# First thresholds spread by matrix products, and the feature parts of the first superblock divided between ScalarE and VectorE

## The chip, the cores and the metric

One core of a Trainium2 chip. The time is device microseconds of one execution; the number given for a kernel is the median of its runs. The engines work side by side, each through its own list of instructions, and wait for each other on semaphores: TensorE (PE), VectorE (DVE), ScalarE (ACT), GpSimd (POOL) and SyncE (SP, which here only issues DMA transfers).

## The reference, cut to what matters

4096 nodes with 128 features, a dense 0/1 adjacency matrix of 4096 x 4096, one graph attention layer and behind it a feed-forward layer with eight experts of which each token takes two. The change lies in the attention layer:

```
x = layernorm(x)
e   = leaky_relu(x @ a[:F] + (x @ a[F:]).T, 0.2)
U   = softmax(where(adj > 0, e, -9e15), axis=1)
prop_u = U @ x
rowsum = sum(U * 0.5 * U, axis=1)
feat = shrink(mix of x + prop_u - x * rowsum)
pu  = U @ feat
out = mix of feat, pu, rowsum and h0
```

The score of a row and a column is a sum of one number each, and leaky_relu has two branches. So exp of it is a product of a row's factor and a column's factor, with one pair of factors for positive scores and another for negative ones. Which pair applies to an edge is a comparison: column score above the negated row score, which is the row's threshold.

## The kernel before

**Work and stages.** The 4096 columns (neighbours) lie in 32 tiles of 128 and are taken in 16 pairs of tiles. The 4096 rows (nodes) lie in eight superblocks of 512. A prologue normalizes x, turns it, computes the two scores of each node, and the factors. Then pass one goes through the eight superblocks with 16 pairs in each; pass two does the same again with the new features, from codes that pass one left in SBUF, while the routing of tokens and experts runs between; the last experts come at the end.

**A pair in pass one.** ScalarE makes signs of a chunk of the adjacency matrix (two instructions, lines 666 and 667, once per two pairs); TensorE turns them (line 1579, in `turn`). VectorE compares the column scores with the thresholds of the superblock's rows (`levels`, line 975, two instructions of 512 columns), joins both to a code (`codes`, line 984), and makes from the code the mask of the negative branch (`negative_masks`, line 994, two). ScalarE makes that of the positive branch (line 675, two). Masks go into a ring of four places. TensorE multiplies them with the features (`sums`, line 1559) and with the squares of the factors (line 1565), and frees the places of the ring. VectorE's unit p is, in order: codes of pair p + 1, the low parts of pair p (first superblock only), the negative masks of pair p, the levels of pair p + 2.

**Feature parts.** The features are multiplied by each column's mantissa and kept as two fp16 numbers, a high part and the rest, the low part, in `v`. A pair has four such quarters: two tiles, two branches. This is done once, in the first superblock, pair by pair. ScalarE makes the high parts of two quarters in even pairs and three in odd ones (line 702); VectorE makes one high part in even pairs (line 955) and three low parts in each (line 961), waiting before the first for ScalarE's high parts of that pair; GpSimd makes one quarter of each pair whole (lines 469 to 472: high part, product in fp32, difference). TensorE waits for VectorE's (`v_done`) and GpSimd's (`quarter_done`) before each pair of the first superblock.

**Thresholds.** The negated row scores stand one node to a partition. TensorE turns them (line 1597) into 32 rows of 128, ScalarE copies those out (line 740), SyncE writes them to DRAM (line 375), and once this has landed reads the 512 of a superblock back into all 128 partitions (line 331); VectorE copies them into its own order (line 970). For later superblocks this reading is done well ahead.

**What sets the order.** Nothing plans at run time: each engine's code is a list in the order in which it is written, and the lists meet at semaphores. In the prologue, per eight tiles, VectorE takes means and variances, ScalarE the square root (line 647), then VectorE normalizes four tiles (line 887) and ScalarE the other four (line 650). TensorE turns each group of four (line 1539), ScalarE copies it out (line 642, `copy_columns`), and TensorE makes the scores from the copy one group later (`first_products`, line 1529). ScalarE's table for exp is loaded by a small instruction (line 659) ahead of the first sign passes.

Of the kernel before, what the change touches and what calls it, by code (L numbers as in the profile page):

```python
# [26 lines left out]
P = 128  # L27
N = 4096
F = 128
T = N // P  # L30
SB = 4
# [36 lines left out]
def program(nc, x, adj, h0, a, temp, gamma, beta, Wr, br, W1, b1, W2, b2, out):  # L68
    with ExitStack() as ctx:
# [54 lines left out]
        colparts = pro[:, 1608:1616]  # L124
        quarter = pro[:, 1664:1792]
        meanvar = pro[:, 1536:1600].rearrange("p (t c) -> p t c", c=2)
# [98 lines left out]
        a_in, w_in = sem("a_in"), sem("w_in")  # L225
        const_done = sem("const_done")
        adj_in = [sem(f"adj_in{n}") for n in range(SLOTS)]
# [7 lines left out]
        factors_ready, parts_ready, squares_ready = sem("factors_ready"), sem("parts_ready"), sem("squares_ready")  # L235
        diag_ready, colmean_done, quarter_done = sem("diag_ready"), sem("colmean_done"), sem("quarter_done")
        thr_out, thr_in, thr_free = sem("thr_out"), sem("thr_in"), sem("thr_free")
# [79 lines left out]
        def _(sp):  # L317
# [58 lines left out]
            sp.wait_ge(thr_out, 16)  # L376
            thresholds(0)
            sp.sem_inc(feat_out, 16)
# [63 lines left out]
        def _(pool):  # L442
# [23 lines left out]
            pool.wait_ge(parts_ready, 1)  # L466
            for t in range(1, T, 2):
                hi, lo = v[:, 1, t, 0:F], v[:, 1, t, F:2 * F]
                nc.gpsimd.tensor_scalar(hi, xn[:, t], mant[:, 1, t:t + 1], None, ALU.mult)
                nc.gpsimd.tensor_scalar(quarter, xn[:, t], mant[:, 1, t:t + 1], None, ALU.mult)  # L470
                pool.drain()  # L471
                nc.gpsimd.tensor_tensor(lo, quarter, hi, ALU.subtract)
                pool.drain().then_inc(quarter_done, 1)

            nc.gpsimd.tensor_copy(wts[:, :, 0], pf[:, 10])
# [161 lines left out]
        def _(act):  # L637
# [6 lines left out]
            for k in range(XG):  # L644
                sl = slice(k * T // XG, (k + 1) * T // XG)
                act.wait_ge(ln_done, k + 1)
                nc.scalar.activation(rstd[:, sl], meanvar[:, sl, 1], ACT.Sqrt).then_inc(sq_done, 1)
                act.wait_ge(affine_ready, k + 1)
                for t in range((2 * k + 1) * SB, (2 * k + 2) * SB):
                    ins = nc.scalar.activation(xn[:, t], xn[:, t], ACT.Identity, scale=rstd[:, t:t + 1],  # L650
                                               bias=nbias[:, t:t + 1])
                ins.then_inc(norm_done[1], 1)
                if k:
                    copy_columns(2 * k - 2)
                    copy_columns(2 * k - 1)
            copy_columns(NG - 2)
            copy_columns(NG - 1)
            act.wait_ge(const_done, 1)
            nc.scalar.activation(small[:, 0, 0:1], meancol[:], ACT.Exp)

# [51 lines left out]
            def superblock(s):  # L712
                for p in range(PAIRS):
# [3 lines left out]
                    if s == 0:  # L717
                        high_parts(xn, 2 * p, QUARTERS[0:2 + p % 2])
                    positive_masks(s, 2 * p, s * PAIRS + p, p)
# [16 lines left out]
            edge_signs(0)  # L736
            edge_signs(1)

            act.wait_ge(f1_turned, 1)
            nc.scalar.activation(thrT, bank[3][0:T, 0:P], ACT.Copy).then_inc(f1_copied, 1)  # L740

            act.wait_ge(exponents_ready, 1)
            nc.scalar.activation(pf[:, 8:12], pf[:, 4:8], ACT.Exp).then_inc(factors_ready, 1)
            act.wait_ge(parts_ready, 1)
            for s in range(S):
# [110 lines left out]
        def _(dve):  # L856
# [62 lines left out]
            nc.vector.tensor_tensor(pf[:, 7], pf[:, 7], pf[:, 12], ALU.subtract)  # L919
            dve.drain().then_inc(exponents_ready, 1)  # L920
            dve.wait_ge(factors_ready, 1)

# [10 lines left out]
            nc.vector.tensor_copy(colmean[:], bank[7][:, P:P + F]).then_inc(colmean_in, 1)  # L933

            sqv = sq[:].rearrange("p t g (k c) -> p g t k c", k=2)
            nc.vector.tensor_tensor(pf[:, 17:19], pf[:, 15:17], pf[:, 15:17], ALU.mult)
            nc.vector.tensor_scalar(pf[:, 19:21], pf[:, 13:15], QS, None, ALU.mult)
            dve.drain()
            nc.vector.tensor_tensor(pf[:, 17:19], pf[:, 17:19], pf[:, 19:21], ALU.mult)
            dve.drain()  # L940
            for c in range(3):
                for k, src in enumerate((pf[:, 15:17], pf[:, 17:19])):
                    nc.vector.tensor_copy(sqv[:, :, :, k, c], src)
                dve.drain()
                if c < 2:
                    for k, src in enumerate((pf[:, 15:17], pf[:, 17:19])):
                        nc.vector.tensor_tensor(src, src, sqv[:, :, :, k, c], ALU.subtract)
                    dve.drain()
            dve.drain().then_inc(squares_ready, 1)

            def low_parts(src, jt, made, own, others):
# [12 lines left out]
                return ins  # L964

            def levels(pair):
                s, p = pair // PAIRS, pair % PAIRS
                if p == 0:
                    dve.wait_ge(thr_in, s * 16 + 16)
                    nc.vector.tensor_copy(by_pair(thr[:, 1, :]), by_tile(thr[:, 0, :]))  # L970
                    dve.drain().then_inc(thr_free, 1)
                if pair > 1:
                    dve.wait_ge(code_done, pair - 1)
                for q in range(2):
                    ins = nc.vector.tensor_scalar(level[:, pair % 2, q], thr[:, 1, :], f2[:, 2 * p + q:2 * p + q + 1],  # L975
                                                  float(POS), ALU.is_lt, ALU.mult)
                ins.then_inc(level_done, 1)

# [71 lines left out]
            def superblock(s):  # L1050
                for p in range(PAIRS):
# [4 lines left out]
                    if s == 0:  # L1056
                        low_parts(xn, 2 * p, p + 1, QUARTERS[2 + p % 2:3], QUARTERS[0:2 + p % 2]).then_inc(v_done, 1)
                    negative_masks(s, 2 * p, pair, p)
# [20 lines left out]

            levels(0)  # L1080
            codes(0)
            levels(1)
            for s in range(S):
                superblock(s)
# [436 lines left out]
        def _(pe):  # L1521
# [286 lines left out]
```

## Time and profile before

| | us |
|---|---|
| median of 3 runs | 819.11 (818.93 to 820.8) |
| profiled execution | 817.66 |
| its span, first to last instruction | 815.9 |
| TensorE busy, matmuls | 736.3 |
| VectorE busy | 651.5 |
| ScalarE busy | 635.7 |
| GpSimd busy | 255.4 |

Busy time is a sum over the whole span; stages with different limits hide in it. The trace's start times count from the first instruction, and the duration beside a merged row ("x3") goes from the start of its first instruction to the end of its last. The prologue ends near 42 us on VectorE, the first superblock of pass one runs from there to about 105 us, the other seven to about 382 us; the rest is pass two and the experts.

### The profile page before, as it was taken

How to read it: one execution, taken by the hardware profiler on the slowest of the kernel's cores; microseconds unless marked ns; L12 is line 12 of the kernel's file. 1: busy time of each engine (PE TensorE's matmuls, PEld its weight loads, DVE VectorE, ACT ScalarE, POOL GpSimd, SP SyncE). 2: the span in 40 equal slices, each digit the busy share in tenths (PEclk: the TensorE clock that was granted, in tenths of full speed). 3: DMA queues.
4: the chain of work that ended last, by engine and by line, in shares of the span. 5: the costliest groups of instructions: out<-in, count | busy, mean ns of one | idle time of the engine just before them, and what ended most of it. 6: DMA issues, size and time to landing. Idle time of an engine off the chain costs nothing.

```text
span 815.9 us, 31377 instructions
## 1 busy us (share of the span) xinstructions
PE 736.3 (90%) x12409; PEld 698.2 (86%) x12409; DVE 651.5 (80%) x2055; ACT 635.7 (78%) x1118; POOL 255.4 (31%) x413
## 2 busy tenths in 40 slices
PE   3837899999999999999988997999989998898897
PEld 2737799999999999999988897999889998787676
DVE  6659999999999999998879988666777658554445
ACT  4648989999999999998676786787777876664443
POOL 2068020505041413132421522130574107701700
PEclk9999999999999999999999999999999999999999
DMA  9245457787878787884393505463166622773101
GB/s 258 70 160 161 159 185 237 256 249 248 242 245 251 246 250 248 257 251 142 118 360 123 170 15 153 124 190 88 45 173 187 171 67 82 222 210 112 50 17 39
DMA packets 115809, 139.31 MB, mean 171 GB/s; under 512 B 8232, under 2 KB 73296, under 8 KB 115664
## 3 DMA queue, kind: packets, MB, share of 16 engines
q1 hardware_dynamic: 100048, 118.59, 47.4%
q0 software_dynamic: 5680, 14.19, 6.0%
q10 hardware_dynamic: 9936, 4.53, 2.0%
q8 instruction: 100, 1.64, 0.8%
q14 instruction: 45, 0.37, 0.1%
HBM read 110.72 MB, written 26.56 MB: 168 GB/s over the span
## 4 chain that ended last, share of the span: by engine, by line
PE 52%; DVE 20%; issue 9%; ACT 6%; POOLq 4%; DVEq 3%; DMA 3%; POOL 3%; SPq 0%; ACTq 0%
PE bank L1559 30%; DVE ring L994 7%; DVE z L975 5%; PE bank L1678 4%; PE bank L1725 3%; PE bank L1710 3%; PE bank L1666 3%; POOLq L471 2%; PE bank L1681 2%; ACT ring L675 2%; PE bank L1529 2%; PE bank L1579 1%; POOL edges L470 1%; DVE edges L984 1%; DMA nat<-feat_dram 1%
## 5 line engine op out<-in xcount | busy, mean ns | idle before, releaser
L1559 PE MATMUL bank<-v,ring 128*128 128x128 f16 x8192 | 542.6, 219 | 44.0 <-DVE ring L994 40.6
L1559 PEld LDWEIGHTS bank<-v,ring 128*128 128x128 bf16 x8192 | 487.9, 97 | 56.2 <-issue 24.9
L675 ACT ACTIVATE ring<-edges,kpow 128x512 bf16<-128x512 int8 x512 | 349.0, 717 | 97.3 <-PE bank L1559 72.0
L1565 PE MATMUL bank<-sq,ring 128*128 128x6 bf16 x2048 | 283.7, 167 | 0.1
L994 DVE TENSOR_SCALAR ring<-edges,kpow 128x512 bf16<-128x512 int8 x512 | 236.9, 495 | 55.7 <-PE bank L1559 47.2
L1565 PEld LDWEIGHTS bank<-sq,ring 128*128 128x128 bf16 x2048 | 196.2, 96 | 0.2 <-issue 0.2
L975 DVE TENSOR_SCALAR z<-thr,f 128x512 uint8<-128x512 f32 x256 | 116.3, 495 | 1.0
L587 POOL DMA_INDIRECT z_dram<-edges,wts x48 | 50.1, 1044 | 160.5 <-DVE wts L1285 123.0
L528 POOL TENSOR_SCALAR t<-xs,mant 128x128 f16<-128x128 f32 x24 | 21.2, 898 | 152.2 <-DVE xs L1027 152.2
L598 POOL DMA_INDIRECT edges<-y_dram,edges x48 | 51.8, 1079 | 24.8 <-issue 24.8
L984 DVE SCALAR_TENSOR_TENSOR edges<-bank,z 128x256 uint32<-128x256 uint32 x128 | 53.5, 418 | 7.5 <-issue 0.2
L768 ACT ACTIVATE edges<-bank,edges,bound 128x128 f32<-128x128 f32 x138 | 54.6, 445 | 4.9 <-PE bank L1666 4.9
L1678 PE MATMUL bank<-edges 128*128 128x128 f32 x276 | 46.0, 289 | 0.5 <-ACT edges L789 0.5
L666 ACT ACTIVATE hT<-stage 128x1024 uint8<-128x1024 f32 x43 | 45.2, 1050 | 0.0
L667 ACT ACTIVATE hT<-stage 128x1024 uint8<-128x1024 f32 x43 | 45.2, 1050 | 0.0
L1579 PE MATMUL bank<-identb,hT 128*128 128x128 bf16 x512 | 39.7, 221 | 2.6 <-DVE colmean L933 1.7
L1666 PE MATMUL bank<-edges 128*128 128x128 f16 x414 | 34.6, 220 | 3.1 <-ACT edges L768 3.1
L1678 PEld LDWEIGHTS bank<-edges 128*128 128x128 f32 x276 | 36.5, 193 | 0.6 <-ACT edges L768 0.6
L1579 PEld LDWEIGHTS bank<-identb,hT 128*128 128x128 bf16 x512 | 29.8, 98 | 3.0 <-DVE colmean L933 2.0
L1666 PEld LDWEIGHTS bank<-edges 128*128 128x128 f16 x414 | 26.0, 98 | 3.9 <-DVE edges L1379 2.3
L1710 PE MATMUL bank<-z,stage 128*128 128x512 f16 x96 | 24.9, 401 | 2.6 <-ACT nat L755 2.4
L755 ACT ACTIVATE nat<-bank,bcol,bound 128x512 f32<-128x512 f32 x16 | 11.7, 774 | 17.2 <-PE bank L1710 17.2
(277 smaller groups left out, 841.0 us busy)
## 6 DMA issues: line engine op xcount, KB each, us to landing
stage<-in_adj SPq DMA_DIRECT2D x43, 1024.0 KB, 5.5
nat<-in_adj SPq DMA_DIRECT2D x21, 1024.0 KB, 5.5
edges<-w_dram SPq DMA_DIRECT2D x69, 256.0 KB
z_dram<-scr SPq DMA_DIRECT2D x18, 512.0 KB, 6.8
edges<-z_dram SPq DMA_DIRECT2D x69, 64.0 KB
y_dram<-edges ACTq DMA_DIRECT2D x69, 64.0 KB, 2.8
v<-v_dram SPq DMA_DIRECT2D x12, 256.0 KB, 4.0
edges<-in_x SPq DMA_DIRECT2D x4, 512.0 KB, 6.0
```

Of the source, the lines that this page charges most:

```text
L587: nc.gpsimd.indirect_dma_start(out=z_dram[s // 2 % 2], in_=zrows[s][:, t, :], in_offset=None, out_offset=bass.IndirectOffsetOnAxis(ap=slot ...
L598: nc.gpsimd.indirect_dma_start(out=back[k][:, slot * 2 * SB + t, :], in_=y_dram[k], out_offset=None, in_offset=bass.IndirectOffsetOnAxis(a ...
L675: nc.scalar.activation(by_tile(ring[:, 0, (2 * p + q) % 4, :]), by_pair(codes8[:, ds((jt + q) * N + s * W, W)]), ACT.Relu, scale=kpow[:, 0 ...
L768: nc.scalar.activation(htile[n % 2][:, c, :], bank[6][:, c * P:(c + 1) * P], ACT.Gelu, bias=btab[k][:, i, c:c + 1], scale=bound[:, 6:7]).t ...
L975: ins = nc.vector.tensor_scalar(level[:, pair % 2, q], thr[:, 1, :], f2[:, 2 * p + q:2 * p + q + 1], float(POS), ALU.is_lt, ALU.mult)
L984: nc.vector.scalar_tensor_tensor(codes32[:, 2 * p:2 * p + 2, s], turned32[m % 2][:, pair % CP * 2:pair % CP * 2 + 2], 7, level32[:, pair % ...
L994: nc.vector.tensor_scalar(by_tile(ring[:, 1, (2 * p + q) % 4, :]), by_pair(codes8[:, ds((jt + q) * N + s * W, W)]), float(NEG), kpow[:, 1, ...
L1559: mm = nc.tensor.matmul(acc[t][:, g * F:(g + 1) * F], lhs, v[:, g, jt + q, k * F:(k + 1) * F], start=lead and g + k == 0 and t % 2 == 0, s ...
L1565: mm = nc.tensor.matmul(squares[:, o:o + 6], lhs, sq[:, jt + q, g, :], start=lead and g == 0 and t == 0, stop=False, skip_group_check=True)
L1579: tr = nc.tensor.transpose(tp[c % 2][:].bitcast(BF16)[:, g * P:(g + 1) * P], twins[:, c % 2, g * P:(g + 1) * P], identb[:])
L1666: mm = nc.tensor.matmul(bank[6][:, c * P:(c + 1) * P], w1t[n % RT][:, a, c * P:(c + 1) * P], zcol[n % 2][:, b * F:(b + 1) * F], start=(a + ...
L1678: mm = nc.tensor.matmul(bank[7][:, 0:F], htile[n % 2][:, c, :], w2t[n % RT][:, c, :], start=(c == 0), stop=False)
```

## The change

*Thresholds of the first superblock.* They no longer come from DRAM. TensorE turns the scores right after the score products, waits for ScalarE's copy, and then makes four products with K = 32: the weights are one column of the identity, spread over 128 columns, and the moving side is the copied block, so that product t puts row t into all partitions. VectorE copies the bank into its order and makes the first levels before it splits the factors. The write to DRAM stays, for the other superblocks; the first read goes.

*Feature parts.* GpSimd makes none. ScalarE makes the high parts of four quarters in pairs 0 and 1 and of three in all others; VectorE one high part from pair 2 on, and four low parts in every pair.

*Squares of the factors.* Both kinds are cast and subtracted in one instruction of 128 columns instead of two of 64, and the whole stands behind the first codes and the second levels.

*ScalarE.* In the prologue the copies of the two groups before stand ahead of each square root instead of behind the normalization; the exp table is loaded behind the first pair of sign passes; the second pair stands behind the exponentials.

```diff
@@ GpSimd: its quarters go
             pool.wait_ge(parts_ready, 1)
-            for t in range(1, T, 2):
-                hi, lo = v[:, 1, t, 0:F], v[:, 1, t, F:2 * F]
-                nc.gpsimd.tensor_scalar(hi, xn[:, t], mant[:, 1, t:t + 1], None, ALU.mult)
-                nc.gpsimd.tensor_scalar(quarter, xn[:, t], mant[:, 1, t:t + 1], None, ALU.mult)
-                pool.drain()
-                nc.gpsimd.tensor_tensor(lo, quarter, hi, ALU.subtract)
-                pool.drain().then_inc(quarter_done, 1)
-
@@ SyncE
             sp.wait_ge(thr_out, 16)
-            thresholds(0)
@@ ScalarE
             for k in range(XG):
                 sl = slice(k * T // XG, (k + 1) * T // XG)
+                if k:
+                    copy_columns(2 * k - 2)
+                    copy_columns(2 * k - 1)
                 act.wait_ge(ln_done, k + 1)
...
                 ins.then_inc(norm_done[1], 1)
-                if k:
-                    copy_columns(2 * k - 2)
-                    copy_columns(2 * k - 1)
             copy_columns(NG - 2)
             copy_columns(NG - 1)
-            act.wait_ge(const_done, 1)
-            nc.scalar.activation(small[:, 0, 0:1], meancol[:], ACT.Exp)
...
-                        high_parts(xn, 2 * p, QUARTERS[0:2 + p % 2])
+                        high_parts(xn, 2 * p, QUARTERS[0:3 + (p < 2)])
...
             edge_signs(0)
-            edge_signs(1)
-
+            act.wait_ge(const_done, 1)
+            nc.scalar.activation(small[:, 0, 0:1], meancol[:], ACT.Exp)
             act.wait_ge(f1_turned, 1)
             nc.scalar.activation(thrT, bank[3][0:T, 0:P], ACT.Copy).then_inc(f1_copied, 1)
             act.wait_ge(exponents_ready, 1)
             nc.scalar.activation(pf[:, 8:12], pf[:, 4:8], ACT.Exp).then_inc(factors_ready, 1)
+            edge_signs(1)
@@ VectorE
             dve.drain().then_inc(exponents_ready, 1)
+
+            def levels(pair):
+                s, p = pair // PAIRS, pair % PAIRS
+                if p == 0 and s == 0:
+                    dve.wait_ge(thr_turned, 1)
+                    nc.vector.tensor_copy(by_pair(thr[:, 1, :]), by_tile(bank[4][:]))
+                    dve.drain().then_inc(thr_free, 1)
+                elif p == 0:
+                    dve.wait_ge(thr_in, s * 16)
...
+            levels(0)
             dve.wait_ge(factors_ready, 1)
...
-                        low_parts(xn, 2 * p, p + 1, QUARTERS[2 + p % 2:3], QUARTERS[0:2 + p % 2]).then_inc(v_done, 1)
+                        made = 3 + (p < 2)
+                        low_parts(xn, 2 * p, p + 1, QUARTERS[made:4], QUARTERS[0:made]).then_inc(v_done, 1)
...
-            levels(0)
             codes(0)
             levels(1)
+            both_kinds = pf[:, 15:19].rearrange("p (k g) t -> p k g t", k=2)
+            for c in range(3):
+                part = sqv[:, :, :, :, c].rearrange("p g t k -> p k g t")
+                nc.vector.tensor_copy(part, both_kinds)
+                dve.drain()
+                if c < 2:
+                    nc.vector.tensor_tensor(both_kinds, both_kinds, part, ALU.subtract)
+                    dve.drain()
+            dve.drain().then_inc(squares_ready, 1)
@@ TensorE
-                        pe.wait_ge(quarter_done, p + 1)
...
-            turn(0, 0, None)
             pe.wait_ge(f1_ready, 1)
             nc.tensor.transpose(bank[3][0:T, 0:P], pf[:, 3], ident[:]).then_inc(f1_turned, 1)
+            pe.wait_ge(f1_copied, 1)
+            for t in range(SB):
+                tr = nc.tensor.matmul(bank[4][:, t * P:(t + 1) * P], ident[0:T, t:t + 1].to_broadcast([T, P]), thrT,
+                                      start=True, stop=True)
+            tr.then_inc(thr_turned, 1)
+            turn(0, 0, None)
```

How this stands in the engines' lists, at three places. The line numbers of the changed kernel are its own; shapes and names tell which row answers to which.

VectorE before, from the split of the factors to the second unit (`sq` the squares, `z` the levels, `edges<-bank,z` the codes, `v` the feature parts, `ring` the masks):

```order
L930 TENSOR_SCALAR mant<-edges 128x64
L933 COPY colmean<-bank 128x128
L936 TENSOR_TENSOR edges<-edges 128x64
L937 TENSOR_SCALAR edges<-edges 128x64
L939 TENSOR_TENSOR edges<-edges 128x64
L943 CAST sq<-edges 128x2x32 x2
...
L970 COPY thr<-thr 128x2x256
L975 TENSOR_SCALAR z<-thr,f 128x512 x2
L984 SCALAR_TENSOR_TENSOR edges<-bank,z 128x2x128
L975 TENSOR_SCALAR z<-thr,f 128x512 x2
L984 SCALAR_TENSOR_TENSOR edges<-bank,z 128x2x128
```

VectorE now, the same place:

```order
L915 COPY thr<-bank 128x2x256
L924 TENSOR_SCALAR z<-thr,f 128x512 x2
...
L941 COPY colmean<-bank 128x128
L963 SCALAR_TENSOR_TENSOR edges<-bank,z 128x2x128
L924 TENSOR_SCALAR z<-thr,f 128x512 x2
L1063 TENSOR_TENSOR edges<-edges 128x64
...
L1071 CAST sq<-edges 128x2x2x32
L1074 TENSOR_TENSOR edges<-edges,sq 128x128
L1071 CAST sq<-edges 128x2x2x32
L963 SCALAR_TENSOR_TENSOR edges<-bank,z 128x2x128
```

The copy of the thresholds and two pairs of levels with the first codes moved ahead of the squares, and the copy reads a PSUM bank.

VectorE's units 1 and 2 of the first superblock before:

```order
L984 SCALAR_TENSOR_TENSOR edges<-bank,z 128x2x128
L961 SCALAR_TENSOR_TENSOR v<-edges,mant,v 128x128 x3
L994 TENSOR_SCALAR ring<-edges,kpow 128x512 x2
L975 TENSOR_SCALAR z<-thr,f 128x512 x2
L984 SCALAR_TENSOR_TENSOR edges<-bank,z 128x2x128
L955 TENSOR_SCALAR v<-edges,mant 128x128
L961 SCALAR_TENSOR_TENSOR v<-edges,mant,v 128x128 x3
```

The same two units now:

```order
L963 SCALAR_TENSOR_TENSOR edges<-bank,z 128x2x128
L953 SCALAR_TENSOR_TENSOR v<-edges,mant,v 128x128 x4
L973 TENSOR_SCALAR ring<-edges,kpow 128x512 x2
L924 TENSOR_SCALAR z<-thr,f 128x512 x2
L963 SCALAR_TENSOR_TENSOR edges<-bank,z 128x2x128
L947 TENSOR_SCALAR v<-edges,mant 128x128
L953 SCALAR_TENSOR_TENSOR v<-edges,mant,v 128x128 x4
```

Each unit has one low part more; every unit from pair 2 on is like the last one here, where before only the even ones had a high part.

ScalarE's prologue before (`rstd` the root, `edges<-edges,rstd` the normalization, `edges<-bank` the copies of turned groups):

```order
L647 ACTIVATE rstd<-edges 128x8
L650 ACTIVATE edges<-edges,rstd 128x128 x4
L647 ACTIVATE rstd<-edges 128x8
L650 ACTIVATE edges<-edges,rstd 128x128 x4
L642 ACTIVATE edges<-bank 128x512 x2
```

And now:

```order
L640 ACTIVATE rstd<-edges 128x8
L643 ACTIVATE edges<-edges,rstd 128x128 x4
L632 ACTIVATE edges<-bank 128x512 x2
L640 ACTIVATE rstd<-edges 128x8
L643 ACTIVATE edges<-edges,rstd 128x128 x4
```

The first two copies, and likewise the two pairs of copies behind them, moved ahead of a root.

## Rows read from the trace of the kernel before

**Rows 1.** Windows: stretch, length, busy time (instructions) per engine, clock, DMA share, GB/s.
```profile
49.90:81.90 32.00, 21.68 (x416) 20.88 (x416) 30.44 (x80) 27.42 (x52) 27.24 (x41) 1.00 0.48 154
83.60:100.90 17.30, 14.20 (x291) 13.48 (x288) 16.55 (x49) 16.57 (x33) 0.00 (x0) 1.00 0.57 181
...
105.30:382.00 276.70, 272.86 (x5843) 271.23 (x5840) 267.81 (x704) 266.11 (x412) 72.94 (x178) 1.00 0.76 237
```

**Rows 2.** Timeline of VectorE, 34 to 53 us: start, duration, instruction, idle before it.
```profile
34.66 0.17 DVE L905 TENSOR_SCALAR edges<-edges 128x32 f32<-128x32 f32 x1
...
37.28 0.20 DVE L924 TENSOR_SCALAR edges<-edges 128x64 uint32<-128x64 uint32 x1 [0.55 <-ACT edges L743]
...
38.14 0.29 DVE L933 COPY colmean<-bank 128x128 f32<-128x128 f32 x1
...
39.04 0.45 DVE L943 CAST sq<-edges 128x64 bf16<-128x64 f32 x2
...
41.14 0.45 DVE L943 CAST sq<-edges 128x64 bf16<-128x64 f32 x2
49.34 0.58 DVE L970 COPY thr<-thr 128x512 f32<-128x512 f32 x1 [7.75 <-DMA thr<-thr_dram]
...
51.03 0.42 DVE L984 SCALAR_TENSOR_TENSOR edges<-bank,z 128x256 uint32<-128x256 uint32 x1
...
52.45 0.42 DVE L984 SCALAR_TENSOR_TENSOR edges<-bank,z 128x256 uint32<-128x256 uint32 x1
```

**Rows 3.** Timeline of SyncE's DMA queue, the thresholds' two transfers.
```profile
37.34 0.50 SPq L375 DMA_DIRECT2D thr_dram<-edges  x1
44.82 0.36 SPq L331 DMA_DIRECT2D thr<-thr_dram  x1
```

**Rows 4.** Chain that ended last, TensorE in the prologue: start, length, link.
```profile
28.51 1.50 PE bank L1529 x8
...
30.97 3.22 PE bank L1529 x16
```

**Rows 5.** Timeline of all engines, prologue.
```profile
14.10 1.12 DVE L887 TENSOR_SCALAR edges<-edges,mean,rstd 128x128 f32<-128x128 f32 x4 [0.53 <-issue]
...
21.19 0.60 ACT L642 ACTIVATE edges<-bank 128x512 f32<-128x512 f32 x1 [0.55 <-PE bank L1539]
...
22.24 0.21 ACT L647 ACTIVATE rstd<-edges 128x8 f32<-128x8 f32 x1 [0.45 <-DVE edges L879]
...
23.05 1.11 DVE L887 TENSOR_SCALAR edges<-edges,mean,rstd 128x128 f32<-128x128 f32 x4
...
31.62 1.28 ACT L659 ACT_TABLE_LOAD   x1
...
36.10 0.63 PE L1600 MATMUL bank<-edges,meancol 128*128 128x128 f32 x2
...
36.80 0.25 ACT L740 ACTIVATE edges<-bank 32x128 f32<-32x128 f32 x1
```

**Rows 6.** Timeline of VectorE, last units of the first superblock.
```profile
95.85 0.42 DVE L984 SCALAR_TENSOR_TENSOR edges<-bank,z 128x256 uint32<-128x256 uint32 x1
96.19 0.86 DVE L961 SCALAR_TENSOR_TENSOR v<-edges,mant,v 128x128 f16<-128x128 f32 x3
...
98.75 0.42 DVE L984 SCALAR_TENSOR_TENSOR edges<-bank,z 128x256 uint32<-128x256 uint32 x1
...
101.03 0.42 DVE L970 COPY thr<-thr 128x512 f32<-128x512 f32 x1
...
102.55 0.42 DVE L984 SCALAR_TENSOR_TENSOR edges<-bank,z 128x256 uint32<-128x256 uint32 x1
...
105.45 0.42 DVE L984 SCALAR_TENSOR_TENSOR edges<-bank,z 128x256 uint32<-128x256 uint32 x1
```

**Rows 7.** Timeline of ScalarE, one even pair: sign passes, then high parts.
```profile
94.44 1.04 ACT L666 ACTIVATE hT<-stage 128x1024 uint8<-128x1024 f32 x1
...
96.34 0.68 ACT L702 ACTIVATE v<-edges,mant 128x128 f16<-128x128 f32 x2
```

More of the change, by code:

```diff
@@ L124, in program @@
         colparts = pro[:, 1608:1616]
-        quarter = pro[:, 1664:1792]
         meanvar = pro[:, 1536:1600].rearrange("p (t c) -> p t c", c=2)
@@ L225, in program @@
         a_in, w_in = sem("a_in"), sem("w_in")
-        const_done = sem("const_done")
+        const_done, thr_turned = sem("const_done"), sem("thr_turned")
         adj_in = [sem(f"adj_in{n}") for n in range(SLOTS)]
@@ L235, in program @@
         factors_ready, parts_ready, squares_ready = sem("factors_ready"), sem("parts_ready"), sem("squares_ready")
-        diag_ready, colmean_done, quarter_done = sem("diag_ready"), sem("colmean_done"), sem("quarter_done")
+        diag_ready, colmean_done = sem("diag_ready"), sem("colmean_done")
         thr_out, thr_in, thr_free = sem("thr_out"), sem("thr_in"), sem("thr_free")
@@ L920, in _ @@
             dve.drain().then_inc(exponents_ready, 1)
+            def levels(pair):
[6 more added lines that the diff above has]
+                    dve.wait_ge(thr_in, s * 16)
+                    nc.vector.tensor_copy(by_pair(thr[:, 1, :]), by_tile(thr[:, 0, :]))
+                    dve.drain().then_inc(thr_free, 1)
+                if pair > 1:
+                    dve.wait_ge(code_done, pair - 1)
+                for q in range(2):
+                    ins = nc.vector.tensor_scalar(level[:, pair % 2, q], thr[:, 1, :], f2[:, 2 * p + q:2 * p + q + 1],
+                                                  float(POS), ALU.is_lt, ALU.mult)
+                ins.then_inc(level_done, 1)
+            levels(0)
             dve.wait_ge(factors_ready, 1)
@@ L933, in _ @@
             nc.vector.tensor_copy(colmean[:], bank[7][:, P:P + F]).then_inc(colmean_in, 1)
[L935 to L949, printed above, removed]
             def low_parts(src, jt, made, own, others):
@@ L964, in low_parts @@
                 return ins
[L966 to L977, printed above, removed]
             def codes(pair):
@@ L1078, in superblock @@
                         shrink()
-            levels(0)
             codes(0)
             levels(1)
+            sqv = sq[:].rearrange("p t g (k c) -> p g t k c", k=2)
+            nc.vector.tensor_tensor(pf[:, 17:19], pf[:, 15:17], pf[:, 15:17], ALU.mult)
+            nc.vector.tensor_scalar(pf[:, 19:21], pf[:, 13:15], QS, None, ALU.mult)
+            dve.drain()
+            nc.vector.tensor_tensor(pf[:, 17:19], pf[:, 17:19], pf[:, 19:21], ALU.mult)
+            dve.drain()
[3 more added lines that the diff above has]
+                nc.vector.tensor_copy(part, both_kinds)
+                dve.drain()
+                if c < 2:
+                    nc.vector.tensor_tensor(both_kinds, both_kinds, part, ALU.subtract)
+                    dve.drain()
+            dve.drain().then_inc(squares_ready, 1)
             for s in range(S):
```

## The prediction

> **What bounds the kernel now.** I first read the table of windows, to see which engine is full in which stage. From 105.3 to 382 us TensorE is busy 272.86 of 276.70 us, VectorE 267.81, ScalarE 266.11: seven superblocks run at TensorE's pace, and there is nothing in them that the change touches. The first superblock is different: between 83.6 and 100.9 us VectorE is busy 16.55 of 17.30 us and TensorE only 14.20 [rows 1]. So before 105 us the end is set by when VectorE's work starts and how long it takes, and a microsecond won there arrives at the end whole, because everything behind it (pass one's other superblocks, pass two, the experts) is chained to it and moves along.
>
> Then the timeline of VectorE. It ends its set-up at 41.6 us (the last pair of casts, 41.14 + 0.45) and does nothing until 49.34 us, idle 7.75 us, for the transfer of the thresholds [rows 2]. SyncE's queue shows why: the write of the thresholds to DRAM is issued at 37.34 us and the read back only at 44.82 us, since it waits for the write to land; the read then takes until 49.3 us [rows 3]. After that VectorE never pauses: the codes of pair 1 start at 52.45 us, those of pair 17 at 105.45 us [rows 2, 6]. These 53.0 us are the 16 units of the first superblock. (The chain of waits leads through GpSimd's feature parts in this stretch, but GpSimd is done with its last one near 82 us while the pairs run to 105; it isn't the bound.)
>
> Two stretches of VectorE's units must be kept apart. While GpSimd works (busy 27.24 of 32.00 us, from 49.9 to 81.9 us) VectorE gets 80 instructions into 32 us, 0.40 us each; when GpSimd is silent (0.00 busy from 83.6 on) it gets 49 into 17.3 us, 0.353 each, of the same kinds [rows 1]. In the silent part an odd unit (three low parts, no high part) takes 98.75 - 95.85 = 2.90 us, an even one (a high part and a drain more) 102.55 - 98.75 = 3.80 us, of which the copy of the next thresholds is 0.42 and its drain, taken as 0.12, together 0.54: 3.26 us [rows 6]. Sixteen units at that price would be 8 x 2.90 + 8 x 3.26 + 0.54 = 49.8 us; they take 53.0, so GpSimd costs VectorE 3.2 us.
>
> **The change part by part.** *Prologue, copies ahead of roots.* ScalarE now copies two turned groups before the next square root. TensorE gains an earlier first product, but the roots now wait for transposes. A round is: root to end of VectorE's normalization, 22.24 to 24.16 = 1.92; four transposes, 0.95 (30.97 less 28.51 + 1.50); products 1.50; transposes 0.95; copy 0.60; hops, some 0.05: 5.95 us [rows 4, 5]. In the kernel before the normalization of tiles 8 to 11 runs from 14.10 to 15.22 us [rows 5]; two copies ahead of its root put it back by about 0.15, to 15.4. Then transposes, products, transposes, copy (4.1 us): second-last root at 19.5; one round on, last root at 25.5 (22.24 before). Its normalization ends at 27.4, then 0.95 + 1.50 + 0.95 + 3.22 (the last sixteen product records [rows 4]) = 34.05 us. Before, the same point is 30.97 + 3.22 = 34.19. So this edit is worth -0.1, and I take zero; its bounds are -0.5 and +0.8, as the slack in each round is a guess.
>
> *Threshold path.* The negated scores are ready at 34.83 (34.66 + 0.17 [rows 2]). TensorE now turns them at once instead of behind the code transposes. ScalarE's table load (1.28) and one pair of sign passes fit between its last copy (31.6, where its table load starts now [rows 5]) and 34.9, and do not delay it. Turning (0.4) and the copy (0.25 [rows 5]) give 35.6. Then four new products of 128x128 in fp32: such a product took 0.63 alone, and four narrow ones took 1.50, so 0.375 each [rows 4]; I take 0.45 each, 1.8 (bounds 1.5 and 2.5). With hops the spread thresholds are there at 37.8 us. VectorE's copy of 512 columns from PSUM is not in the trace: from SBUF 512 columns took 0.42, from PSUM 128 columns took 0.29, four times which is 1.16 [rows 2, 6]; I take 0.7. Drain 0.1, two level masks 0.9 to 1.0: 39.6 us.
>
> The Trainium skill ("VectorE: DVE Perf Modes", the errata section) gives a copy out of PSUM 120 cycles plus one per column at 0.96 GHz, an estimate of 0.66 us for this one. No row here shows it, and by it the sum would be 0.04 us shorter.
>
> The rest is the same work behind it. From 37.28 to 38.14 the powers and mantissas: 0.86, to 40.45. The column mean's copy and the first three instructions of the squares, 38.14 to 39.04: 0.90. Codes and levels, 51.03 to 52.45: 1.42. Five steps of the squares, before 2.10 / 4 = 0.525 each (39.04 to 41.14), now one instruction of double width instead of two: between half and all of 0.525; I take 0.36, 1.8 in all [rows 2]. That puts the codes of pair 1 at **44.6 us against 52.45: -7.85**. ScalarE is ready: its sign passes of the third chunk and four high parts come behind 40.4 and take 1.9 + 1.2, to 43.6, and VectorE's first low part stands at 44.95. The second sign pass, now behind the exponentials, ends near 39.1 and the turning of that chunk is wanted at 47.8 only. Cost nothing. The threshold write now queues behind a later chunk load, so its landing moves to about 48, and the load of chunk 5 waits for it; ScalarE wants chunk 5 at pair 6, near 65 us, so 17 us of cover.
>
> *Feature parts.* GpSimd's 16 (three instructions each) go. VectorE makes a fourth low part in every unit: (0.86 in a row of three, start of one to start of the next 0.79/3) 0.26 each. It makes one high part in all units from pair 2 on, none in the first two; a high part with its drain is 3.26 - 2.90 = 0.36 [rows 6]. So 14 units of 2.90 + 0.26 + 0.36 = 3.52 and two of 3.16, plus the copy 0.54: 56.15 us **against 53.0: +3.15**. This uses the silent price, as GpSimd has only four small instructions left there. ScalarE gets 0.3 us more per two pairs; it was busy 16.57 of 17.30 us [rows 1], 96% of a period of 2.90 + 3.26 = 6.16 us for two pairs, 5.9; now 6.2 of 7.0, so it gets easier.
>
> Which price is right is where a page bears. The slowdown ends when GpSimd ends [rows 1]. The Trainium skill ("SBUF — State Buffer", "Who interferes with whom") says that VectorE's copies and scalar operations in a two-port mode and GpSimd exclude each other for a whole instruction, and adds two-input ones for GpSimd's reads. By that rule all of the 3.2 us goes; if something else slowed the first half, none does, and that is the first rival.
>
> *Sum.* -7.85 + 3.15 - 0.0 = **-4.7 us**. The profiled execution took 817.66 us (span 815.9 and 1.8 around it), so 813.0; it lies 1.45 below the median of 819.11, and against the median the forecast is **814.4 us**.
>
> **Rivals.**
> *A, the slowdown stays.* The 3.2 us come not from GpSimd but from the first pairs themselves (TensorE and DMA starting). Then 53.0 + 16 x 0.26 + 7 x 0.36 - 0.36 = 59.3, +6.3, and the gain is 1.5: 817.6. For it: no run without GpSimd has been seen. Against: instruction prices change right at 82 us. 10%.
> *B, the roots delay the prologue.* If the earlier first product wins nothing and every root waits in full, 3.3 us (25.5 less 22.24) go onto the path: -1.4, 817.7. For it: VectorE and ScalarE stand in a loop there; against: TensorE's 2.45 us per group was the bound and its last four groups fit. 10%.
> *C, slower: ScalarE's lead is lost.* Each low part waits for ScalarE's high part, which in even pairs stands behind 1.9 us of sign passes (94.44 to 96.34 [rows 7]). If ScalarE got to them only when VectorE's masks of the pair before are out, low parts would wait 1.9 + 0.9 = 2.8 us from there, less the 1.3 us of levels and codes: 1.5 in each of 8 even pairs, 12 us, hence +7.3: 826.4. It decides from 0.9 us per even pair ((4.7 + 2.5) / 8). For it: ScalarE is the fullest engine. Against: in the pair for which its two high parts are out at 97.02 (96.34 + 0.68), VectorE gets to its low parts only behind 98.75 + 0.34 + 0.19, near 99.3; a lead of 2.3 us [rows 6, 7], and VectorE's unit grows more than ScalarE's. 4%.
> *D, the levels are early but the pairs aren't.* Something that the DMA wait hid (code fetch, the new order of the set-up) takes more than half of the 7.85: at 4 us lost, 818.4. 6%.
>
> **How the numbers follow.** Forecast 70% (including a gain up to 9 if the new products and casts are at their low ends). A measurement tells 0.3%, 2.5 us, from no change. A, B and D lie within it, 26% together, though their upper halves can still gain over 2.5: I give same 16%, slower 5%, faster 79%. Unknown terms: products -0.3/+0.7, copy -0.3/+0.5, casts -0.5/+0.8, prologue -0.5/+0.8, feature parts -0.4/+1; seldom all at one end, so 812.4 to 816.8 for the forecast alone, and to 817.8 to take in A and B.
>
> **What would show it.** The codes of pair 1 near 44.6 us, VectorE without a long DMA wait; 16 units in 56 us, ending near 100.6; units of 3.5 us from the first on; TensorE's dense stretch after it as long as now (276 us); TensorE's last product of the prologue near 34.1. Wrong, if units take 3.9 us with GpSimd silent (A), if the prologue's products end at 37 (B), or if low parts show idle time ended by ScalarE (C).

## The result, and the profile after

| | before | changed |
|---|---|---|
| median, 20 runs each | 818.97 (815.68 to 823.61) | 814.66 (811.65 to 819.12) |
| ratio | | 0.9942, interval 0.9925 to 0.9958 |
| profiled execution | 817.66 | 813.57 |
| its span | 815.9 | 811.8 |
| codes of pair 1 | 52.45 | 44.86 |
| codes of pair 17 | 105.45 | 101.24 |

The change makes the kernel faster by 0.58% (0.42 to 0.75), 4.3 us between the medians; 814.4 was forecast. In the two traces VectorE enters the second superblock 4.21 us earlier, and the span is 4.1 us shorter.

The windows of the changed kernel, over the stretches of [rows 1], the last one moved with the end of the first superblock (columns as there: TensorE's products, its weight loads, VectorE, ScalarE, GpSimd, then granted clock, DMA share, GB/s):

```profile
49.90:81.90 32.00, 24.93 (x486) 23.95 (x484) 30.29 (x92) 28.82 (x56) 0.00 (x0) 1.00 0.53 167
83.60:100.90 17.30, 12.19 (x249) 11.57 (x248) 16.39 (x50) 13.59 (x25) 0.00 (x0) 1.00 0.52 157
101.20:377.90 276.70, 273.31 (x5854) 271.87 (x5853) 268.19 (x705) 266.85 (x413) 74.33 (x180) 1.00 0.77 236
```

GpSimd's column is empty in the first stretch, and VectorE gets 92 instructions into 32 us, 0.348 each, near what only the silent part had before (0.353); the mix now has more of the short low parts, so the units below tell it better. Behind the first superblock little changed: of a stretch of the same 276.70 us TensorE is busy 273.31 (272.86 before). The codes of pair 127, the last of pass one, before and now:

```profile
376.44 0.42 DVE L984 SCALAR_TENSOR_TENSOR edges<-bank,z 128x256 uint32<-128x256 uint32 x1
```

```profile
371.52 0.42 DVE L963 SCALAR_TENSOR_TENSOR edges<-bank,z 128x256 uint32<-128x256 uint32 x1
```

From the codes of pair 17 to these it was 270.99 us and is 270.28. The changed kernel is 4.92 us ahead here and 4.1 at the end of the span: in these two executions 0.7 us was won in the seven superblocks and 0.8 us lost behind them. What did that wasn't looked into.

VectorE from the scores to the first unit, which answers to [rows 2]:

```profile
34.63 0.17 DVE L894 TENSOR_SCALAR edges<-edges 128x32 f32<-128x32 f32 x1
...
37.71 0.69 DVE L915 COPY thr<-bank 128x512 f32<-128x512 f32 x1 [1.00 <-PE bank L1592]
...
38.53 0.88 DVE L924 TENSOR_SCALAR z<-thr,f 128x512 uint8<-128x512 f32 x2
39.32 0.19 DVE L932 TENSOR_SCALAR edges<-edges 128x64 uint32<-128x64 uint32 x1
...
40.17 0.29 DVE L941 COPY colmean<-bank 128x128 f32<-128x128 f32 x1
...
40.38 0.41 DVE L963 SCALAR_TENSOR_TENSOR edges<-bank,z 128x256 uint32<-128x256 uint32 x1
...
41.50 0.22 DVE L1063 TENSOR_TENSOR edges<-edges 128x64 f32<-128x64 f32 x1
...
42.20 0.45 DVE L1071 CAST sq<-edges 128x128 bf16<-128x128 f32 x1
...
44.17 0.45 DVE L1071 CAST sq<-edges 128x128 bf16<-128x128 f32 x1
...
44.86 0.42 DVE L963 SCALAR_TENSOR_TENSOR edges<-bank,z 128x256 uint32<-128x256 uint32 x1 [0.23 <-issue]
```

The wait of 7.75 us for the thresholds' transfer is gone; what is left is 1.00 us, ended by TensorE. The PSUM copy took 0.69 us. SyncE's queue, against [rows 3]:

```profile
39.42 0.50 SPq L374 DMA_DIRECT2D thr_dram<-edges  x1
44.58 0.38 SPq L326 DMA_DIRECT2D nat<-in_adj  x1
```

The write goes at 39.42 us. What stands behind its landing goes at 44.58 us: now the load of chunk 5, for which no engine is waiting yet.

The units, VectorE against [rows 6]. First one full unit from pair 2 on, then the last two:

```profile
51.24 0.42 DVE L963 SCALAR_TENSOR_TENSOR edges<-bank,z 128x256 uint32<-128x256 uint32 x1
51.58 0.28 DVE L947 TENSOR_SCALAR v<-edges,mant 128x128 f16<-128x128 f32 x1
51.77 1.30 DVE L953 SCALAR_TENSOR_TENSOR v<-edges,mant,v 128x128 f16<-128x128 f32 x4
52.99 0.88 DVE L973 TENSOR_SCALAR ring<-edges,kpow 128x512 bf16<-128x512 int8 x2
53.78 0.88 DVE L924 TENSOR_SCALAR z<-thr,f 128x512 uint8<-128x512 f32 x2
54.76 0.42 DVE L963 SCALAR_TENSOR_TENSOR edges<-bank,z 128x256 uint32<-128x256 uint32 x1
...
79.92 1.29 DVE L953 SCALAR_TENSOR_TENSOR v<-edges,mant,v 128x128 f16<-128x128 f32 x4
81.32 0.88 DVE L973 TENSOR_SCALAR ring<-edges,kpow 128x512 bf16<-128x512 int8 x2
...
97.72 0.42 DVE L963 SCALAR_TENSOR_TENSOR edges<-bank,z 128x256 uint32<-128x256 uint32 x1
...
101.24 0.42 DVE L963 SCALAR_TENSOR_TENSOR edges<-bank,z 128x256 uint32<-128x256 uint32 x1
```

From 51.24 to 54.76 is 3.52 us; the units from pair 2 on are the same within 0.02, but for one of 3.70 (its masks begin at 81.32, later than usual) and one of 4.07 with the copy of the next thresholds. No low part shows idle time in front of it. The prologue, ScalarE's roots and TensorE, against [rows 4, 5]. The first score products, before:

```profile
15.91 1.84 PE L1529 MATMUL bank<-acol,edges 128*128 128x2 f32 x8 [3.49 <-ACT edges L642]
```

And now:

```profile
12.26 1.83 PE L1523 MATMUL bank<-acol,edges 128*128 128x2 f32 x8
...
19.34 0.20 ACT L640 ACTIVATE rstd<-edges 128x8 f32<-128x8 f32 x1
...
25.40 0.20 ACT L640 ACTIVATE rstd<-edges 128x8 f32<-128x8 f32 x1
...
27.37 1.12 PE L1533 MATMUL bank<-ident,edges 128*128 128x128 f32 x4 [1.00 <-DVE edges L876]
...
30.73 3.41 PE L1523 MATMUL bank<-acol,edges 128*128 128x2 f32 x16
```

TensorE's first products begin at 12.26 instead of 15.91 us. But the last root is at 25.40 instead of 22.24 us, TensorE stands 1.00 us for the normalization behind it, and its last products begin at 30.73, as before (30.76).

### The profile page after: what moved, and what is told of

It reads as the page before. It is cut to its first block, busy times and chain, and to the rows that moved or that the text cites. A ratio compares the mean times of both kernels' runs of the same rounds, so it can differ in the third digit from the quotient of the medians.

```text
span 811.8 us, 31329 instructions
## 1 busy us (share of the span) xinstructions
PE 740.9 (91%) x12417; PEld 703.0 (87%) x12417; DVE 653.2 (80%) x2072; ACT 639.0 (79%) x1128; POOL 224.3 (28%) x365
## 4 chain that ended last, share of the span: by engine, by line
PE 43%; DVE 22%; issue 18%; ACT 5%; DVEq 3%; POOL 3%; DMA 3%; POOLq 2%; SPq 0%; ACTq 0%
PE bank L1553 23%; DVE ring L973 7%; DVE z L924 5%; PE bank L1676 4%; PE bank L1723 3%; PE bank L1664 3%; PE bank L1708 2%; PE bank L1679 2%; ACT ring L663 1%; DVE edges L963 1%; DMA nat<-feat_dram 1%; PE bank L1533 1%; PE bank L1573 1%; PE bank L1523 1%; PE bank L1654 1%
```

## The experiments

All but e9 were run 6 to 12 times, beside the kernel before. Each ratio is to the runs of before taken beside that version (their medians are 818.49 to 819.5 us); e5 to e8 ran on another chip than the rest of e1 to e10, so medians are best compared through the ratios. The codes are read from each profile, "16 units" is the difference of the two.

| | codes of pair 1 | of pair 17 | 16 units | median | ratio to before, interval |
|---|---|---|---|---|---|
| before | 52.45 | 105.45 | 53.00 | | |
| changed | 44.86 | 101.24 | 56.38 | 814.66 | 0.9942 (0.9925 to 0.9958) |
| e1 thresholds only | 45.19 | 99.69 | 54.50 | 813.49 | 0.9930 (0.9904 to 0.9955) |
| e2 features only | 52.43 | 108.67 | 56.24 | 820.42 | 1.0032 (1.0006 to 1.0058) |
| e3 GpSimd beside | 44.95 | 105.92 | 60.97 | 820.70 | 1.0018 (0.9995 to 1.0041) |
| e4 copies behind | 44.77 | 101.19 | 56.42 | 813.69 | 0.9944 (0.9923 to 0.9966) |
| e5 one copy ahead | 42.49 | 98.81 | 56.32 | 812.40 | 0.9927 (0.9899 to 0.9954) |
| e6 more on ScalarE | 44.92 | 98.54 | 53.62 | 812.32 | 0.9915 (0.9885 to 0.9945) |
| e7 all on ScalarE | 44.85 | 98.21 | 53.36 | 812.03 | 0.9908 (0.9879 to 0.9936) |
| e8 e5 and e6 | 42.48 | 96.10 | 53.62 | 810.09 | 0.9890 (0.9859 to 0.9920) |
| e9 squares apart (one execution) | 45.04 | 101.34 | 56.30 | 815.5 | |
| e10 e5 and e7 | 42.48 | 94.87 | 52.39 | 809.91 | 0.9887 (0.9862 to 0.9913) |

The medians' intervals overlap for neighbours in this table; where two versions lie within 2 us, the verdict here rests on the positions in the traces.

**e1, the thresholds alone.** The changed kernel with this back:

```diff
+            for t in range(1, T, 2):
...
+                nc.gpsimd.tensor_scalar(hi, xn[:, t], mant[:, 1, t:t + 1], None, ALU.mult)
+                nc.gpsimd.tensor_scalar(quarter, xn[:, t], mant[:, 1, t:t + 1], None, ALU.mult)
...
+                nc.gpsimd.tensor_tensor(lo, quarter, hi, ALU.subtract)
...
-                        high_parts(xn, 2 * p, QUARTERS[0:3 + (p < 2)])
+                        high_parts(xn, 2 * p, QUARTERS[0:2 + p % 2])
...
-                        low_parts(xn, 2 * p, p + 1, QUARTERS[made:4], QUARTERS[0:made]).then_inc(v_done, 1)
+                        low_parts(xn, 2 * p, p + 1, QUARTERS[2 + p % 2:3], QUARTERS[0:2 + p % 2]).then_inc(v_done, 1)
...
+                        pe.wait_ge(quarter_done, p + 1)
```

> The changed kernel with the old division of the feature parts: GpSimd makes a quarter of each pair again, ScalarE two or three high parts, VectorE three low parts. Main theory (the start is worth 7.6 us, and the feature parts give back 3.4): codes of pair 1 near 45 us, sixteen units of VectorE in 53.0 us as before, codes of pair 17 near 98 us, time 7.5 us below the kernel before and 3.3 below the changed one. Rival (GpSimd could not have kept up with the earlier start: in the changed kernel it was silent until 48.4 us in mid-list, so its first quarter would be late and the 16 units would wait for it): codes of pair 17 at 101 us or later, no better than the changed kernel.

The start came as expected, the units did not: 54.50 us instead of 53.0, so codes of pair 17 at 99.69 and not 98. It is still 1.55 us ahead of the changed kernel there (813.49 against 814.66, intervals overlapping). The rival is wrong too: GpSimd was in time. None of VectorE's 16 units has an idle time that another engine ended, and no wait of TensorE there ends with GpSimd. Its rows:

```profile
43.30 0.80 POOL L468 TENSOR_SCALAR v<-edges,mant 128x128 f16<-128x128 f32 x1 [7.98 <-issue]
44.09 1.01 POOL L469 TENSOR_SCALAR edges<-edges,mant 128x128 f32<-128x128 f32 x1
45.75 0.43 POOL L471 TENSOR_TENSOR v<-edges,v 128x128 f16<-128x128 f32 x1 [0.65 <-issue]
...
81.66 0.43 POOL L471 TENSOR_TENSOR v<-edges,v 128x128 f16<-128x128 f32 x1
```

It starts at 43.30 us and ends its last quarter near 82 us, almost as before. Only, before, its first two quarters and a half lay in VectorE's wait for the DMA, where they slowed nobody. Moving VectorE's start forward by 7.3 us puts all of GpSimd's work beside VectorE's, and that costs 1.5 us more (4.7 us against 3.2, over the 49.8 that the prediction works out for silent units).

**e2, the feature parts alone**, in the kernel before (the same lines the other way round).

> The kernel before with the new division of the feature parts alone (GpSimd none, ScalarE three or four high parts, VectorE one high and four low). Main theory: codes of pair 1 at 52.5 us as before, sixteen units in 56.2 us, so 3.2 us slower than the kernel before. Rival (GpSimd was on the path, as the chain of waits has it): faster than before. With silent units at 3.52 us each in either case.

Sixteen units in 56.24 us, pair 17 at +3.22, the median 1.1 us over that of before measured with it (819.3), the ratio +0.32% (0.06 to 0.58, so 0.5 to 4.8 us): slower, as the main theory has it. So GpSimd's quarters, which the chain of waits names as the path in this stretch, were not; taking them off GpSimd alone loses.

**e3, GpSimd beside.** Does GpSimd's running slow VectorE, with nobody waiting for it?

```diff
+            for t in range(1, T, 2):
+                nc.gpsimd.tensor_scalar(spareh, ident[:], mant[:, 1, t:t + 1], None, ALU.mult)
+                nc.gpsimd.tensor_scalar(quarter, ident[:], mant[:, 1, t:t + 1], None, ALU.mult)
+                pool.drain()
+                nc.gpsimd.tensor_tensor(sparel, quarter, spareh, ALU.subtract)
+                pool.drain()
```

> The changed kernel, and GpSimd besides makes sixteen times its old three instructions of the same shapes from constants into scratch that nobody reads, nobody waiting for it. Main theory (GpSimd's running stretches VectorE's instructions): VectorE's units while GpSimd works take 3.7 to 3.8 us instead of 3.52, the sixteen units 59 us instead of 56.4, and the time is 3 us above the changed kernel. Rival A (the slowdown of before belongs to the first pairs, not to GpSimd): units stay at 3.52, same time as the changed kernel.

Pair 17 stands at 105.92 instead of 101.24, the units take 60.97: 4.6 us more where 2.6 were expected, and 6 us between the medians. One unit of VectorE, the same list of instructions as the one of the changed kernel shown above:

```profile
52.37 0.43 DVE L972 SCALAR_TENSOR_TENSOR edges<-bank,z 128x256 uint32<-128x256 uint32 x1
52.71 0.35 DVE L956 TENSOR_SCALAR v<-edges,mant 128x128 f16<-128x128 f32 x1
52.98 1.41 DVE L962 SCALAR_TENSOR_TENSOR v<-edges,mant,v 128x128 f16<-128x128 f32 x4
54.31 1.04 DVE L982 TENSOR_SCALAR ring<-edges,kpow 128x512 bf16<-128x512 int8 x2
55.28 1.03 DVE L933 TENSOR_SCALAR z<-thr,f 128x512 uint8<-128x512 f32 x2
56.41 0.42 DVE L972 SCALAR_TENSOR_TENSOR edges<-bank,z 128x256 uint32<-128x256 uint32 x1
```

4.04 us instead of 3.52, where 3.7 to 3.8 were expected. Low parts (two inputs from SBUF), masks and levels (one input) are all stretched; the codes, which read PSUM and one SBUF operand, keep their 0.42. With GpSimd silent, the units are 3.52 again (91.29 to 94.81). Rival A is dead. The Trainium skill ("SBUF — State Buffer", "Who interferes with whom") says that GpSimd contends with VectorE's instructions in a two-port mode, where one shuts the other out for a whole instruction, and with those of two SBUF inputs while GpSimd reads SBUF, but not with one that has a single SBUF input outside those modes. The trace agrees on who is slowed, and on the codes' being exempt (0.42 and 0.43 us in the rows above, 0.42 without GpSimd); whether a block lasts a whole instruction these rows don't show.

**e4, the copies behind the normalization again** (the two lines of the prologue's diff undone).

> The changed kernel with ScalarE's copies of turned groups behind the normalization again, as before the change. Main theory (the earlier first product and the later roots cancel): the last product of the prologue ends at 34.2 us again and the time is that of the changed kernel within 0.5 us. Rival: the copies ahead were a gain, and it is 1 us or more slower; rival B: they were a loss, and it is 1 us or more faster.

Pair 1 at 44.77 against 44.86, pair 17 at 101.19 against 101.24: nothing, as predicted. The median was 1 us lower, within its interval.

**e5, one copy ahead.** Between the two:

```diff
                 if k:
                     copy_columns(2 * k - 2)
-                    copy_columns(2 * k - 1)
                 act.wait_ge(ln_done, k + 1)
...
                 ins.then_inc(norm_done[1], 1)
+                if k:
+                    copy_columns(2 * k - 1)
```

> The changed kernel with only the first of the two copies ahead of each root and the second behind the normalization. In the changed kernel the root waits for the second copy (25.40 us against 22.24 before), so TensorE stands 1.0 us twice for VectorE's normalization. Main theory: roots go back to about 17.8 and 22.3 us, the first products stay at 12.3, TensorE runs without a gap from 15.2 us and its last product ends at 31.6 us instead of 34.1; all behind it comes 2.5 us earlier, and the time is 2.5 us below the changed kernel. Rival (something else holds the prologue, the loading of the features or VectorE's statistics): the last product at 33.5 us or later, time as the changed kernel's.

ScalarE's roots and TensorE:

```profile
17.70 0.21 ACT L639 ACTIVATE rstd<-edges 128x8 f32<-128x8 f32 x1 [0.75 <-DVE edges L869]
...
22.18 0.21 ACT L639 ACTIVATE rstd<-edges 128x8 f32<-128x8 f32 x1 [0.32 <-DVE edges L869]
...
25.04 1.09 PE L1534 MATMUL bank<-ident,edges 128*128 128x128 f32 x4
...
28.38 3.41 PE L1524 MATMUL bank<-acol,edges 128*128 128x2 f32 x16
```

The last products begin at 28.38 instead of 30.73 us, the codes of pairs 1 and 17 come 2.4 us earlier, the median is 812.40. The earlier first product and the early root can both be had; the changed kernel pays for one with the other.

The profiled execution of this version took 816.72 us, though, more than the changed kernel's, with its first pass ending 1.9 us earlier. The windows of that execution, then of the changed kernel's:

```profile
380.00:400.00 20.00, 19.21 (x253) 19.03 (x251) 14.23 (x34) 12.10 (x23) 8.07 (x23) 0.83 0.26 81
...
680.00:750.00 70.00, 62.96 (x841) 56.21 (x841) 38.32 (x137) 43.79 (x103) 23.01 (x24) 0.95 0.59 174
750.00:809.00 59.00, 55.51 (x374) 42.47 (x375) 31.75 (x123) 26.12 (x36) 18.09 (x17) 0.95 0.08 23
```

```profile
380.00:400.00 20.00, 20.00 (x299) 20.00 (x297) 16.34 (x40) 14.35 (x28) 10.14 (x28) 0.91 0.38 117
...
680.00:750.00 70.00, 62.96 (x849) 55.99 (x847) 40.19 (x141) 43.71 (x103) 25.16 (x25) 0.97 0.60 174
750.00:809.00 59.00, 54.21 (x376) 41.53 (x374) 31.34 (x124) 26.22 (x36) 17.18 (x18) 0.98 0.12 32
```

TensorE's granted clock, a mean of stretches at its levels of 2.4 and 1.2 GHz, is 0.83 instead of 0.91 at the pass's end and lower in the last two stretches. The clock differs between executions of one kernel. This version's twelve have means over the whole span of 0.981 to 0.994, and its two slowest (816.72 and 818.84 us) have the two lowest, 0.983 and 0.981; the changed kernel's twenty have 0.985 to 0.994, its slowest (819.12 us) 0.985. The trace of e9, without this edit, also shows 0.83 in the first of these windows. So the longer end of this one execution is no sign against the edit; that the edit leaves the clock alone isn't shown.

**e6, ScalarE takes one more.** `3 + (p < 2)` becomes `3 + (p < 2 or p % 2)` at both places.

> The changed kernel, but ScalarE makes all four high parts in odd pairs too; VectorE makes one only in even pairs from 2 on. Main theory (VectorE is the bound of the first superblock and ScalarE has 0.8 us per two pairs to spare): odd units of 3.16 us instead of 3.52, sixteen units in 53.9 us, 2.5 us below the changed kernel. Rival C (ScalarE's lead is short): VectorE's low parts wait for high parts, and the units stay at 3.5 us on average or longer.

Odd units 3.16 us, pair 17 at 98.54: 2.70 us earlier, of which 2.5 were expected. ScalarE had the room.

**e7, ScalarE takes all four** (`QUARTERS[0:4]`, `made = 4`).

> The changed kernel, but ScalarE makes all four high parts in every pair and VectorE none. ScalarE then needs for two pairs 1.9 (signs) + 2.5 (masks) + 2.4 (high parts) = 6.7 us, VectorE 2 x 3.16 = 6.3. Main theory: ScalarE becomes the bound at about 6.8 us for two pairs against 7.04 now: sixteen units in 54 to 54.5 us, some 2 us below the changed kernel, VectorE with idle time ended by ScalarE. Rival (the waits between ring, masks and high parts add up): 57 us or more, slower than the changed kernel.

53.36 us, better than thought, since ScalarE now runs without a pause (busy 11.00 of the 11.00 us from 84 to 95 us) and VectorE's high parts are all gone. ScalarE's lead does run out, at the place that rival C named. Two of VectorE's rows of this version:

```profile
58.26 1.14 DVE L953 SCALAR_TENSOR_TENSOR v<-edges,mant,v 128x128 f16<-128x128 f32 x4 [0.33 <-ACT v L690]
...
64.94 1.14 DVE L953 SCALAR_TENSOR_TENSOR v<-edges,mant,v 128x128 f16<-128x128 f32 x4 [0.26 <-ACT v L690]
```

Six such waits, 1.7 us in all: even with ScalarE as full as it gets, a wait is 0.3 us and not 1.5.

**e8 and e10, both gains.**

> The one copy ahead of each root together with the four high parts of ScalarE in odd pairs. If both gains are on the path, which is one chain, they add: codes of pair 1 near 42.3 us, codes of pair 17 near 96.2, 5 us below the changed kernel, 809.6. Rival: the earlier start meets a transfer (the thresholds of superblock 1 or a chunk of the matrix) and part is lost.

> One copy ahead of each root, and all four high parts on ScalarE in every pair. VectorE's sixteen units took 53.36 us with all four and 53.62 with four in odd pairs alone, so after the start at 42.5 us the codes of pair 17 stand at 95.8 us, 0.3 us before the combined version; the time is 5 us below the changed kernel and not to be told from the combined version's 810.1.

They add: e8 has pair 1 at 42.48 and pair 17 at 96.10, where 42.3 and 96.2 were expected; e10 has 94.87, 0.9 earlier than expected, its units taking 52.39 us where those of e7 take 53.36: three waits for ScalarE's high parts instead of six, the first at 74.97 us instead of 58.26. Why ScalarE's lead lasts longer there wasn't followed. Medians 810.09 and 809.91, ratios 0.9890 and 0.9887: both beat the changed kernel, by 4 to 5 us, and are the same to within what can be told.

**e9, the squares' instructions apart.** One execution.

```diff
-                nc.vector.tensor_copy(part, both_kinds)
+                for k in range(2):
+                    nc.vector.tensor_copy(part[:, k], both_kinds[:, k])
```

(and the subtraction likewise)

> The changed kernel with the squares' casts and subtractions in two instructions of 64 columns again, each pair with the shared drain, at their new place. The term was priced at 0.36 us a step fused against 0.525 apart, and the changed kernel shows 0.50. If fusing brought next to nothing (the instruction's time goes by columns, not by the instruction, here), the five steps take 2.6 us instead of 2.5 and the codes of pair 1 start within 0.2 us of 44.86. If the price has other causes (the new place, other work beside it), the apart form takes 3 us or more there.

The steps begin at 42.25 and the codes of pair 1 at 45.04 us, 2.79 later; in the changed kernel 42.20 and 44.86, 2.66. Fusing ten small instructions into five is worth 0.13 us.

## Why the prediction was right, point by point

- **Where the end is set.** Right: what VectorE gains by 105 us arrives at the end. In all twelve traces it is 270.3 to 271.0 us from the codes of pair 17 to those of pair 127. The stretch behind that differs by several us from execution to execution, but the medians follow: each one less its version's codes of pair 17 is 711.8 to 715.0 us.
- **Prologue, -0.1.** Right. Forecast: second-last root 19.5, last root 25.5, last product ended at 34.05. Measured 19.34, 25.40, 34.14 (30.73 + 3.41). e4 shows the neutrality, e5 that it was the sum of a gain and a loss of 2.4 us each. Rival B was wrong because TensorE's earlier start was worth as much as the later roots cost.
- **Start of the units, -7.85.** Measured -7.59, out of errors that partly cancel. The four fp32 products took 2.07 us and not 1.8, but next to none of the 0.4 us set aside for hops was needed, so they ended at 37.68 (37.8 forecast); that is luck. The PSUM copy took 0.69 (0.7), factors' split begun at 39.32 (39.6 forecast). Codes and levels took 1.12 us (40.38 to 41.50), not 1.42: the levels lay beside GpSimd before (0.97, now 0.87), and the codes of pair 1, which must wait for them to be done, no longer stand right behind. The five steps of the squares took 2.42 us (42.20 to 44.62), and 2.66 with what stands between them and the codes, not 1.8: this is the mis-sized term, 0.6 to 0.9 us too small. I took a price between half and all of the old one; e9 shows that nearly all stays, as two casts of 64 columns took 0.45 us together and so did one of 128.
- **Feature parts, +3.15.** Measured +3.38. A unit of 3.52 us was forecast and is in every trace that divides the parts in this way, while GpSimd is silent; nearly 0.2 us of the rest is the one unit whose masks begin late (low parts at 79.92, masks at 81.32, 1.40 us instead of 1.22), for no reason that the rows show. e2 has it by itself, +3.2. The choice between the price with and without GpSimd was right (e3).
- **Rival A** fell in e3. **Rival C** is real as a mechanism, far from deciding here; e7 had to give ScalarE a high part more in every pair to see it, at 0.3 us. **Rival D**: no sign of it, as 7.59 of the 7.85 us arrived. GpSimd's silence until 48.38 us, which I didn't foresee, delays only the last two of its four small instructions, and no engine waits for them in the first superblock.
- **Threshold write.** I had it land at about 48 us; it landed by 44.58. The cover was larger than said.
- **Sum.** -7.59 + 3.38 = -4.21 in the trace, -4.7 forecast, -4.3 between the medians. The forecast was set against a median of 819.11 for the kernel before, which is 818.97 over 20 runs: that the median of the changed kernel, 814.66, lies within 0.3 us of the 814.4 forecast is closer than the terms were, and partly luck.

What I had in the sum and did not draw from it: the two halves of the change pull in opposite ways, -7.85 and +3.15, so that the first alone should do better. It does, though by less than the 3.15, since GpSimd's work costs 4.7 us there and not 3.2: e1 is 1.55 us ahead at pair 17. The versions without GpSimd that give ScalarE more, e6 and e7, are 2.7 and 3.0 us ahead of the changed kernel and 1.2 and 1.5 ahead of e1.

That doesn't show that dropping GpSimd pays. The rival was not run: e1 with VectorE's eight high parts given to ScalarE, which would then make three in every pair. By an estimate from [rows 6], 0.36 us for each high part, its units would take 54.50 - 8 x 0.36 = 51.6 us, less than the 53.62 and 53.36 of e6 and e7. ScalarE should keep up: in e7, with eight high parts in two pairs, its full round took 6.68 us (58.26 to 64.94), and six take less.

## What to carry to other kernels

When an engine is freed from a wait, ask what other engines did during that wait: GpSimd's work beside an idle VectorE was free here, beside a busy one it cost VectorE an eighth of GpSimd's own running time. Take the price of an instruction from rows with the neighbours it will have. Where a helper engine feeds two consumers in turn, put between them what is needed next, and not both copies on one side; and give work taken from a slow engine to the one with slack in that stage, read from a window, not to the one that sets the pace.

## What the hardware showed that I had not expected

GpSimd idles 7.8 to 9.0 us, ended by nothing that the profile shows, once after its reduction over partitions, in front of the first arithmetic instruction between two tensors or with a tensor and a column: until 44.00 us before, 43.30 in e1, 48.38 in the changed kernel, 47.41 in e2. In the last two, two plain copies come first and run at once, and the idle time begins behind them (9.04 us in e2, 7.83 in the changed kernel). Before and in e1 it begins at the end of the reduction, and the wait for VectorE's mantissas lies inside it. So it goes with the place in GpSimd's list more than with the time. The cause wasn't tried.

GpSimd's 38 us of small instructions cost VectorE 4.6 us in e3 and 4.7 in e1, an eighth; in the kernel before, where 32 us of them lay beside a busy VectorE, it was 3.2 us, a tenth. Executions of one kernel differ by 7 us and more, the slowest mostly, though not in e4, with a low granted clock of TensorE, so that for changes of 2 us the position of one landmark in the trace told more than the end.
